# Perceiver layer on one core: the feed-forward products on two column tiles of TensorE

### Which function is being tuned?

```python
x = x + xattn(ctx_4096, layernorm(x), ...)
h = layernorm(x)                      # (2, 32, 512): 64 rows
ffn_out = silu(h @ ffn_gate_w.T) * (h @ ffn_up_w.T) @ ffn_down_w.T     # 512 -> 1248 -> 512
x = x + approx_out + ffn_out          # approx_out: 7 products of 128 -> 512 ("fuse")
x = x + moe(layernorm(x), ...)        # main product 512 -> 512, plus lora over 8 experts
```

### What was edited?

Each group of hidden units is now two column pieces (384 and 240) of both halves of the 1248: the first 624 units go to partitions 0 to 63 of a bank, the others to partitions 64 to 127. Elementwise work and turning run on 128 partitions, and ScalarE copies the turned blocks out. Every product into `z_ps` becomes two of 256 columns, one per half of the partitions. The residuals x1 and x2 enter by a product with the identity. The down weights are loaded in five transfers, and the output is stored in two.

```diff
-FCH = [(i * P, min(P, F - i * P)) for i in range((F + P - 1) // P)]
-NF = len(FCH)
-FBANKS = [(0, 512, 0), (512, 512, 4), (1024, F - 1024, 8)]
+FH = F // 2
+FCH = [(i * P, min(P, FH - i * P)) for i in range((FH + P - 1) // P)]
+NFH = len(FCH)
+NF = (F + P - 1) // P
+FBANKS = [(0, 3 * P), (3 * P, FH - 3 * P)]
 S = 128
+HALF = N // 2
...
     n = FBANKS[j][1]
-    if j == 2:
-        return banks[6][0:T, 0:n], banks[6][0:T, n:2 * n]
-    return banks[2 + 2 * j][0:T, 0:n], banks[3 + 2 * j][0:T, 0:n]
+    return banks[2 + j][:, 0:n], banks[4 + j][:, 0:n]
...
+        act_rows, sig, hT, tT = laid_over(hs, (P, FH), (P, FH), (32, T), (P, T))
...
-            sp.dma_start(ffn2_sb[:, 0:(NF - 1) * N], ffn2a).then_inc(ld_down, 16)
-            sp.dma_start(ffn2_sb[0:FCH[-1][1], (NF - 1) * N:NF * N], ffn2b).then_inc(ld_down, 16)
-            sp.wait_ge(y_out, 1)
-            sp.dma_start(out, xn2).then_inc(stored, 16)
-            sp.wait_ge(stored, 16)
+            last = FCH[-1][1]
+            sp.dma_start(ffn2_sb[:, 0:4 * N], ffn2a[:, 0:4 * N]).then_inc(ld_down, 16)
+            sp.dma_start(ffn2_sb[0:last, 4 * N:5 * N], ffn2a[0:last, 4 * N:5 * N]).then_inc(ld_down, 16)
+            sp.dma_start(ffn2_sb[0:P - last, 5 * N:10 * N], ffn2a[last:P, 4 * N:9 * N]).then_inc(ld_down, 16)
+            sp.dma_start(ffn2_sb[P - last:P, 5 * N:9 * N], ffn2a[0:last, 5 * N:9 * N]).then_inc(ld_down, 16)
+            sp.dma_start(ffn2_sb[P - last:last, 9 * N:10 * N], ffn2b).then_inc(ld_down, 16)
+            for half, done in enumerate((y_left, y_right)):
+                sp.wait_ge(done, 1)
+                sp.dma_start(out[:, half * HALF:(half + 1) * HALF], xn2[:, half * HALF:(half + 1) * HALF])\
+                  .then_inc(stored, 16)
+            sp.wait_ge(stored, 32)
...
-            for j, (_, n, _) in enumerate(FBANKS):
+            for j, (f0, n) in enumerate(FBANKS):
                 act.wait_ge(gu_ready, j + 1)
-                if j >= 1:
-                    act.wait_ge(gu_used, j)
-                act.activation(sig[:, 0:n], gate_up(banks, j)[0], ACT.Exp, scale=-1.0).then_inc(gu_exp, 1)
+                act.activation(sig[:, f0:f0 + n], gate_up(banks, j)[0], ACT.Exp, scale=-1.0).then_inc(gu_exp, 1)
+            act.wait_ge(act_in, 1)
+            act.activation(actT[:, 0:3, :], view(banks[6], 0, P, 0, [[P, 3], [1, P]]), ACT.Copy).then_inc(actT_ready, 1)
+            act.wait_ge(act_in, 2)
+            last = FCH[-1][1]
+            act.activation(actT[:, 3, :], banks[0][:, 0:P], ACT.Copy).then_inc(actT_ready, 1)
+            act.activation(actT[0:last, 4, :], banks[0][0:last, P:2 * P], ACT.Copy).then_inc(actT_ready, 1)
+            act.wait_ge(y_ready, 1)
+            act.activation(x2[:, HALF:N], z_ps[T:2 * T, 0:HALF], ACT.Copy).then_inc(x2_right, 1)
             act.wait_ge(top_exp_in, 1)
             act.activation(mo[:, 200:201], mo[:, 199:200], ACT.Exp).then_inc(top_exp, 1)
+            act.wait_ge(moe_out, 1)
+            act.activation(xn2[:, HALF:N], z_ps[T:2 * T, 0:HALF], ACT.Copy).then_inc(y_right, 1)
...
-            def act_turned(j):
-                _, n, c0 = FBANKS[j]
-                dve.wait_ge(act_in, j + 1)
-                nb = (n + P - 1) // P
-                whole = n // P
-                v.tensor_copy(actT[:, c0:c0 + whole, :], view(banks[j % 2], 0, P, 0, [[T, whole], [1, T]]))\
-                 .then_inc(actT_ready, 1)
-                if whole < nb:
-                    w = n - whole * P
-                    v.tensor_copy(actT[0:w, c0 + whole, :], banks[j % 2][0:w, whole * T:nb * T]).then_inc(actT_ready, 1)
-
-            for j, (f0, n, _) in enumerate(FBANKS):
+            for j, (f0, n) in enumerate(FBANKS):
                 gate_ps, up_ps = gate_up(banks, j)
                 dve.wait_ge(gu_exp, j + 1)
-                s_ = sig[:, 0:n]
+                s_ = sig[:, f0:f0 + n]
                 link(v.tensor_scalar(s_, s_, 1.0, None, ALU.add))
                 link(v.reciprocal(s_, s_))
                 link(v.tensor_tensor(s_, gate_ps, s_, ALU.mult))
+                dve.wait_ge(gu_ready, 3 + j)
                 v.tensor_tensor(act_rows[:, f0:f0 + n], up_ps, s_, ALU.mult).then_inc(gu_used, 1)
-                if j >= 1:
-                    act_turned(j - 1)
-            act_turned(2)
             dve.wait_ge(y_ready, 1)
-            link(v.tensor_tensor(x2, z_ps[0:T, :], x1, ALU.add))
+            link(v.tensor_copy(x2[:, 0:HALF], z_ps[0:T, 0:HALF]))
+            dve.wait_ge(x2_right, 1)
...
-            v.tensor_tensor(xn2, z_ps[0:T, :], x2, ALU.add).then_inc(y_out, 1)
+            v.tensor_copy(xn2[:, 0:HALF], z_ps[0:T, 0:HALF]).then_inc(y_left, 1)
...
-            def hidden(j):
-
-                f0, n, _ = FBANKS[j]
-                for which, bank in enumerate(gate_up(banks, j)):
-                    for k in range(NK):
-                        w = up_sb[:, k * F + f0:k * F + f0 + n] if which else gate_sb[:, k, f0:f0 + n]
-                        last = mm(bank, xnT[:, k, :], w, start=k == 0, stop=k == NK - 1)
+            def hidden(which, j):
+
+                f0, n = FBANKS[j]
+                bank = gate_up(banks, j)[which]
+                for k in range(NK):
+                    for half in range(2):
+                        at = half * FH + f0
+                        w = up_sb[:, k * F + at:k * F + at + n] if which else gate_sb[:, k, at:at + n]
+                        last = mm(bank[half * T:(half + 1) * T, :], xnT[:, k, :], w, start=k == 0, stop=k == NK - 1)
                 last.then_inc(gu_ready, 1)
 
             def turn_hidden(j):
-                f0, n, _ = FBANKS[j]
+
                 pe.wait_ge(gu_used, j + 1)
-                pe.wait_ge(tmp_ready, 1)
-                if j == 2:
-                    pe.wait_ge(actT_ready, 1)
-                for i in range((n + P - 1) // P):
-                    w = min(P, n - i * P)
-                    last = pe.transpose(banks[j % 2][0:w, i * T:(i + 1) * T], act_rows[:, f0 + i * P:f0 + i * P + w],
-                                        id_sb[0:T, 0:T])
+                for i in range(3) if j == 0 else range(3, NFH):
+                    c0, w = FCH[i]
+                    at = i * P if j == 0 else (i - 3) * P
+                    last = pe.transpose((banks[0] if j else banks[6])[0:w, at:at + P], act_rows[:, c0:c0 + w], id_sb[:, :])
                 last.then_inc(act_in, 1)
 
+            def both_halves(lhs, rhs, at, start=False, stop=False):
+
+                for half in range(2):
+                    last = mm(z_ps[half * T:(half + 1) * T, 0:HALF], lhs, rhs[:, at + half * HALF:at + (half + 1) * HALF],
+                              start=start, stop=stop)
+                return last
+
             def down(j):
-                _, n, c0 = FBANKS[j]
-                pe.wait_ge(actT_ready, j + 1 if j < 2 else 4)
-                for i in range(c0, c0 + (n + P - 1) // P):
+
+                pe.wait_ge(actT_ready, 3 if j else 1)
+                for i in range(3) if j == 0 else range(3, NFH):
                     w = FCH[i][1]
-                    last = mm(z_ps[0:T, :], actT[0:w, i, :], ffn2_sb[0:w, i * N:(i + 1) * N],
-                              start=False, stop=i == NF - 1)
+                    for half in range(2):
+                        last = both_halves(actT[0:w, i, half * T:(half + 1) * T], ffn2_sb[0:w, :], (half * NFH + i) * N,
+                                           stop=i == NFH - 1 and half == 1)
                 return last
 
+            hidden(0, 0)
+            hidden(0, 1)
             pe.wait_ge(ld_up, 16)
-            hidden(0)
-            hidden(1)
+            hidden(1, 0)
+            hidden(1, 1)
+            pe.wait_ge(ld_late, 64)
+            both_halves(id_sb[0:T, 0:T], x1, 0, start=True)
+            pe.wait_ge(tmp_ready, 1)
+            both_halves(gp[:, 0:T], fuse_sb, 0)
+            for m in range(1, 4):
+                both_halves(gp[:, (3 + m) * T:(4 + m) * T], fuse_sb, m * N)
             turn_hidden(0)
-            hidden(2)
-            pe.wait_ge(ld_late, 64)
-            for m in range(G + 1):
-                w = fuse_sb[:, m * N:(m + 1) * N]
-                lhs = gp[:, 0:T] if m == 0 else gp[:, (3 + m) * T:(4 + m) * T]
-                mm(z_ps[0:T, :], lhs, w, start=m == 0, stop=False)
+            for m in range(4, G + 1):
+                both_halves(gp[:, (3 + m) * T:(4 + m) * T], fuse_sb, m * N)
             turn_hidden(1)
-            pe.wait_ge(ld_down, 32)
+            pe.wait_ge(ld_down, 80)
             down(0)
-            turn_hidden(2)
-            down(1)
-            down(2).then_inc(y_ready, 1)
+            down(1).then_inc(y_ready, 1)
...
             def main_product(k):
-                mm(z_ps[0:T, :], xnT[:, k, :], moe2_sb[:, k * N:(k + 1) * N], start=k == 0, stop=False)
-
+                both_halves(xnT[:, k, :], moe2_sb, k * N)
+
+            both_halves(id_sb[0:T, 0:T], x2, 0, start=True)
...
```

(12 more changed lines are left out.)

### What does the profiler show before the change?

One profiled execution on the slowest core, in us unless ns is written; L12 is line 12 of the kernel. 1 busy time (PEld: TensorE's weight loads), 2 busy tenths in 40 slices (PEclk: granted clock), 3 DMA queues, 4 the chain that ended last, 5 costly groups with the idle time before them and its releaser, 6 DMA issues. The chain is left out here.

```text
span 355.5 us, 8325 instructions
## 1 busy us (share of the span) xinstructions
PE 250.3 (70%) x3432; PEld 137.9 (39%) x3436; DVE 255.5 (72%) x689; ACT 100.2 (28%) x201; POOL 81.6 (23%) x69
## 2 busy tenths in 40 slices
PE   0300489267678885958897879999878827999682
PEld 0300136143455442734544646566535105343230
DVE  5988998777937788486897497998987553484243
ACT  1000156424234452354533372444331000000000
POOL 9600490541124420133500161401100010000000
PEclk9999999969869997698998799999988555999966
DMA  6600000073007430013600195505201600000000
GB/s 187 259 1 0 0 1 4 8 75 38 3 5 78 46 39 2 4 14 41 69 3 3 44 372 57 60 4 195 94 2 24 267 0 0 0 2 0 0 0 15
DMA packets 74417, 17.90 MB, mean 50 GB/s; under 512 B 72710, under 2 KB 72902, under 8 KB 73740
## 3 DMA queue, kind: packets, MB, share of 16 engines
q1 hardware_dynamic: 73708, 13.77, 20.2%
q10 hardware_dynamic: 672, 3.60, 2.7%
HBM read 12.69 MB, written 0.13 MB: 36 GB/s over the span
## 5 line engine op out<-in xcount | busy, mean ns | idle before, releaser
L1458 PE MATMUL v_ps<-qc,wv 128*128 128x512 f16 (+2 forms) x216 | 53.7, 376 | 5.7 <-DVE vt L960 4.5
L960 DVE STREAM_TRANSPOSE vt<-v_ps 128x512 f32<-128x512 f32 (+2 forms) x72 | 44.0, 641 | 7.8 <-PE v_ps L1458 7.3
L1484 PEld LDWEIGHTS z_ps<-px,vt 128*32 128x32 f32 (+1 forms) x1376 | 30.8, 128 | 25.5 <-issue 24.2
L491 POOL TENSOR_TENSOR md<-mx,cst 128x440 f32<-128x440 f32 (+1 forms) x16 | 19.1, 1194 | 91.2 <-DVE mx L973 91.2
L1484 PE MATMUL z_ps<-px,vt 128*32 128x30 f32 (+1 forms) x1376 | 35.9, 213 | 4.5 <-ACT gc L588 2.0
L394 POOL TENSOR_TENSOR qc<-fs,f 128x1320 f16<-128x1320 f32 (+1 forms) x12 | 30.0, 2505 | 34.0 <-DVE qc L989 34.0
L632 ACT ACTIVATE px<-pn,cst 128x440 f32<-128x440 f32 (+1 forms) x48 | 27.9, 648 | 22.0 <-DVE pn L1013 21.9
L1458 PEld LDWEIGHTS v_ps<-qc,wv 128*128 128x128 bf16 x216 | 17.9, 100 | 24.5 <-DVE vt L960 7.4
L1422 PE MATMUL s_ps<-qc,qbd 128*128 128x30 f16 x688 | 20.0, 178 | 9.7 <-DVE qbd L1003 7.0
L1422 PEld LDWEIGHTS s_ps<-qc,qbd 128*128 128x128 f16 x688 | 19.3, 98 | 15.8 <-issue 15.3
L971 DVE SCALAR_TENSOR_TENSOR sc<-s_ps,cst,sc 128x440 f32<-128x440 f32 (+1 forms) x32 | 21.1, 659 | 5.0 <-ACT sc L606 4.1
(11 more groups left out here) (276 smaller groups left out, 419.6 us busy)
## 6 DMA issues: line engine op xcount, KB each, us to landing
qbd<-qc SPq DMA_DIRECT2D x36, 88.0 KB, 3.9
gate_sb<-in_gate SPq DMA_DIRECT2D x1, 2496.0 KB, 9.2
qbd<-in_up SPq DMA_DIRECT2D x1, 2496.0 KB, 9.1
vt<-in_ffn2a SPq DMA_DIRECT2D x1, 2304.0 KB, 8.4
oh<-in_fuse ACTq DMA_DIRECT2D x1, 1792.0 KB, 7.1
qbd<-qc SPq DMA_DIRECT2D x16, 80.0 KB, 3.3
oh<-in_moe ACTq DMA_DIRECT2D x1, 1024.0 KB, 9.5
upgate_sb<-in_upgate SPq DMA_DIRECT2D x1, 512.0 KB, 3.5
```

What stands on the lines that cost most here:

```text
L491: pool.tensor_tensor(view(md, 0, P, 0, [[K, n], [1, K]]), view(mx, 0, P, 0, [[1, n], [0, K]]), view(cst, 0, P, CONST_AT["i10"][0], [[0, n] ...
L960: v.transpose(view(vt, 0, P, at, [[oc, n], [1, SLOT]]), v_ps[:, (c % 2) * 512:(c % 2) * 512 + n * SLOT]).then_inc(vt_ready, 1)
L1458: last = mm(v_ps[:, (c % 2) * 512:(c % 2) * 512 + n * SLOT], wv[:, w:w + P], qc[:, o:o + n * SLOT], start=part == 0, stop=part == 2)
L1484: last = mm(z_ps[p0:p0 + oc, o:o + PB * K], w, px[:, a:a + PB * K], start=True, stop=True)
```

### How fast was the old version?

| | before |
|---|---|
| median time (3 runs) | 360.18 us (356.87 to 361.88) |
| profiled execution | 357.32 us, span 355.5 us |
| TensorE busy | 250.3 us (70%) |
| VectorE busy | 255.5 us (72%) |
| TensorE from 299.80 to 334.07 us: chain | gate and up 18.34 us, fuse 6.01, down 8.89, turning 1.04 |
| granted clock 296 to 300 us, 300 to 304.5, 304.5 to 334 | 0.50, 0.74, 1.00 |

### Did it help?

Run time went down by 4.6%.

The changed kernel takes 342.83 us (340.07 to 345.39) beside 359.36 us before (four runs, one more than in the table above): a ratio of 0.954, 95% interval 0.948 to 0.960. Medians here are over all runs of a kernel, while ratios leave out runs in the slow state, over 1.5% above the fastest of the same kernel. Its profiled execution took 344.6 us, with a span of 342.8. TensorE is busy 237.6 us (69%) where it was 250.3, VectorE 247.8 us (72%) where it was 255.5.

A forecast was written before the change was run, and what follows sets the result against it. The prediction took gapless TensorE work as the bound, its prices halved if array halves share. It put y 15.7 us sooner and 2 us saved behind it, and wrote 360.2 - 17.5 = 342.7; forecast 343 us, range 338 to 352.

The forecast's parts named there:

- gate and up: Gate and up products in the feed-forward stage: 18.3 us before, forecast 9.4 with sharing, the first part still at the low clock.
- down: Down products that end the feed-forward stage: 8.9 us before, forecast 4.3 if the halves share the time.
- the stretch: TensorE's gapless chain from the end of the gated products to the last down product: 34.3 us, forecast 15.7 shorter.
- Residual and fuse: Fuse products between up and down: 6.0 us before, forecast 3.4 with sharing and with the residual included.
- 0.5 us left over for hand-overs: Allowance in the feed-forward chain for hand-overs, 0.5 us, called a guess.
- 17.5 us: Total saving taken off the 360.2 us kernel time, giving 342.7 us.
- Behind the stretch: After y: last product from 1.95 to 1.0 us, additions shrink to copies, main products save some 0.5; 2 us together.
- VectorE off the path: Silu on VectorE, from 304.4 on, was to end near 311.3, while TensorE still has fuse products to do.
- The condition of the sharing: Products issued alternately on two array halves: if they share the time, every price halves; without sharing, 361 us.

### Why was the prediction right?

**The forecast was 343 us, and 342.83 was measured; the main cause is that products on two column tiles of 64 run at the same time.** With only the order in TensorE's queue changed, so that the products of the two tiles stand too far apart to meet in the feed-forward stage, the kernel takes 358.88 us beside 361.0 before the change. Its stretch from the first gate product to the end of the down products lasts 34.8 us, where the changed kernel has 19.4 and the one before 34.3. The chain of waits puts TensorE without a gap in that stretch before and after the change, so the price of its products is the price of the stage.

In the table, "turns of two" has the queue alternate every two products of each tile, "runs in each group" has all products of a group for the lower tile and then all for the upper, and "tiles far apart" does so over several groups.

| us, by the chain of waits | before | changed | turns of two | runs in each group | tiles far apart |
|---|---|---|---|---|---|
| gate and up | 18.34 | 10.15 | 10.12 | 11.73 | 17.87 |
| fuse (with the residual, except before) | 6.01 | 3.91 | 5.04 | 6.82 | 7.48 |
| turning | 1.04 | 0.85 | 0.85 | 0.85 | 0.86 |
| down | 8.89 | 4.49 | 4.53 | 6.37 | 8.03 |
| the stretch | 34.3 | 19.4 | 20.5 | 25.8 | 34.8 |
| the kernel, median | 359.36 | 342.83 | 346.27 | 348.42 | 358.88 |

**The sum.** The forecast had the stretch at 18.6 us, 15.7 less than before; it lasts 19.4, 14.9 less. Gate and up were put at 9.4 and took 10.15: at the full clock 16 records of 384 columns take 2.58 us and 16 of 240 take 1.62, so the four groups would take 8.4, which leaves 1.0 of the forecast for the low clock. The first 3.06 us ran at a granted clock of 0.50, the 1.2 GHz level, and the first group took 4.33 us, 1.75 more than at the full clock. This part differs between executions: with one more reciprocal on VectorE and TensorE's products unchanged, the clock left 0.50 after 2.19 us and the first group took 3.84.

Residual and fuse were put at 3.4 and took 3.91, and down was put at 4.3 and took 4.49. The forecast halved the prices there and left nothing for changes between kinds of products. The residual contracts 64 rows and stands between products that contract 128, and each such change costs about 0.14 us. The 20 records with the residual took 2.46 us, about 0.3 more than ten pairs at the pace of 0.216 us at which pairs follow each other inside the group; the 12 records behind the first turning took 1.45, about 0.15 more than six pairs, and down, behind the second turning, about 0.17 more. These excesses are estimates from that pace. The 0.5 us left over for hand-overs was in these terms and nowhere else.

**Where the number was lucky.** The forecast took off 17.5 us, though its own terms, 15.7 and 2, add up to 17.7; the medians lie 16.5 apart. It started from 360.2 us, the median of three runs, where four give 359.36, and the two misses nearly cancel. Behind the stretch, 2 us were forecast and 2.0 came in the profiled execution (21.43 to 19.47). That, too, went with the clock: the changed kernel had a granted clock of 0.99 from 332 to 338 us, while the same instructions ran at 0.50 and took 20.36 us with one more reciprocal on VectorE, and 20.66 with the tiles far apart. The gain there is 0.8 to 2.0 us.

**VectorE off the path: right.** Silu was forecast to end while TensorE still had fuse products to do. It ends 2.6 us before the turning that needs it, and with one more reciprocal of 2.55 us in it the stretch lasts 18.9 us and the kernel 341.28.

**The condition of the sharing was put too narrowly.** The forecast let the halves share because the change issues them alternately. Turns need not be strict: with two products of each tile in turn, gate and up take 10.12 us and down 4.53, as with one. TensorE reaches about three records ahead in its queue for the other tile. With runs of 8 records that is enough for most of the sharing (11.73 us for gate and up); with runs of 12 and 8 the down products go up to 6.37, and with runs of 20 to 8.03. The reach accounts for both: if four records are shared at each change of tile, runs of 12, 12, 8 and 8 leave 28 records' time and runs of 20 leave 36, 6.0 and 7.8 us at 0.216 us each, an estimate. Why the reach is three is not shown.

The rest of the change, silu on 128 partitions and copies on ScalarE among it, brought little: with the tiles far apart the kernel stands at 0.9925 of before (0.9874 to 0.9977), and the experts' products still share there.

### What carries over to other kernels?

Where a chain shows TensorE without a gap, and its products use 64 of the 128 columns, put two independent products on the two halves of the output partitions, close together in the queue: the same columns streamed took 4.49 us in place of 8.89 here. Keep the runs for one tile to four records (two f32 products), which cost nothing here, and put products that contract 64 rows outside a group that contracts 128, not between its members: between them, residual and fuse took 5.04 us in place of 3.91. Not every difference of rows counts: products with 112 rows shared with products of 128. Then look at what VectorE has to spare in the shortened stage: here it was 2.6 us, with its passes spread over 128 partitions as well.

### What did the runs show of the hardware?

- Two f32 products of 64 columns each, on different output halves, share TensorE fully: 16 records of 240 columns took 1.62 us, 0.101 per record, while on one tile alone, in the kernel with the tiles far apart, the first six such records of a run started 0.202 us apart (310.63 to 311.64).
- Products start out of the order of the queue when their tile is free and only about three records for the other tile wait ahead of them: in the kernel with the tiles far apart, at the one boundary from the lower to the upper tile, the first upper record started at 311.45 us, and three lower records ahead of it in the queue at 311.64 us and later. The Trainium skill, TensorE: Matmul & The Clock Gate, Part 3 (What overlaps and what doesn't), says that matmuls start and end strictly in program order; the trace differs, and so does the time, since turns of two cost nothing (4.53 against 4.49 us for the down products).
- Going between products of 64 and of 128 contracted rows stops the sharing and costs about 0.14 us: with turns of two, steps of 0.57 us for two records that need 0.43. The Trainium skill, TensorEngine Tiling (Array Packing), Key Properties, says that a change of tiling mode drains the engine; this trace agrees.
- Products of 112 and of 128 contracted rows do share: in the down products with runs in each group, a lower record of 112 rows started at 323.10 us and an upper one of 128 rows at 323.11; in the changed kernel the first pair with 112 rows started 0.216 us after the last with 128, the pace of the pairs before.
- What lies ahead of the stretch, the same code in every kernel, ended at 299.1 to 303.9 us in the profiled executions, so one span against another is good to some 5 us only.
